# Routing groups of two batches, the first norm finished by the tenth step, and the residual sum one step earlier

**Profiler page.** How to read it: one execution, slowest core, us unless ns; L and a number is a source line. 1 busy time by engine, 2 the same in 40 slices (tenths; PEclk the granted TensorE clock), 3 DMA queues, 4 the chain that set the end, 5 groups by cost and what they waited for, 6 DMA issues and landing times.

```text
span 200.7 us, 4713 instructions
## 1 busy us (share of the span) xinstructions
PE 164.0 (82%) x1169; PEld 138.4 (69%) x1169; DVE 134.3 (67%) x619; ACT 115.8 (58%) x345; POOL 130.4 (65%) x186
## 2 busy tenths in 40 slices
PE   5868999999999999740710689999999999999910
PEld 2357777877667787520200479999999999999910
DVE  3778889989899899998301465676676576674110
ACT  4788899898887897420000175665666566566400
POOL 4563943578878877887751333767867676787640
PEclk9999999999999999998585559999999999999995
DMA  3999230000001001101111222322212220001000
GB/s 100 302 447 423 102 100 0 2 30 28 27 27 31 27 28 30 40 32 35 53 53 40 56 64 59 94 75 72 72 54 75 67 69 36 39 22 44 34 4 0
DMA packets 10137, 14.50 MB, mean 72 GB/s; under 512 B 2217, under 2 KB 8235, under 8 KB 9726
## 3 DMA queue, kind: packets, MB, share of 16 engines
q1 hardware_dynamic: 7328, 9.16, 14.1%
q0 software_dynamic: 2416, 4.77, 6.9%
q10 hardware_dynamic: 366, 0.27, 0.5%
HBM read 9.42 MB, written 5.22 MB: 73 GB/s over the span
## 4 chain that ended last, share of the span: by engine, by line
PE 44%; POOL 19%; issue 13%; DVE 11%; DMA 4%; ACT 3%; SPq 1%; POOLq 1%; ACTq 0%; DVEq 0%
PE bank L639 18%; POOL expert_rows L394 10%; PE bank L629 9%; PE banks_kv L629 9%; POOL resid L432 3%; POOL rstd L404 2%; DMA x_sb<-x 2%; POOL rstd L443 2%; PE banks_kv L546 1%; DVE stat L850 1%; DMA expert_rows<-rows,pos 1%; DVE rows L956 1%; PE banks_kv L623 1%; PE bank L623 1%; PE banks_proj L602 1%
## 5 line engine op out<-in xcount | busy, mean ns | idle before, releaser
L461 POOL DMA_INDIRECT out<-done,got x39 | 39.5, 1012 | 12.5 <-issue 9.8
L639 PE MATMUL bank<-w_sb,hid 128*128 x312 | 42.2, 280 | 0.0
L639 PEld LDWEIGHTS bank<-w_sb,hid 128*128 128x128 f32 x312 | 38.8, 196 | 0.4 <-issue 0.3
L394 POOL DMA_INDIRECT expert_rows<-rows,pos x32 | 32.1, 1002 | 9.1 <-issue 8.5
L1090 DVE SCALAR_TENSOR_TENSOR done<-bank,gate,got 128x128 f32<-128x128 f32 x39 | 13.6, 348 | 15.9 <-PE bank L639 15.7
L629 PE MATMUL banks_kv<-got_T,w_tile 128*128 128x128 f32 x160 | 22.4, 286 | 0.3 <-ACT got_T L758 0.3
L629 PE MATMUL bank<-got_T,w_tile 128*128 128x128 f32 x152 | 21.1, 284 | 0.8 <-ACT got_T L758 0.8
L629 PEld LDWEIGHTS banks_kv<-got_T,w_tile 128*128 128x128 f32 x160 | 20.6, 202 | 0.5 <-ACT got_T L758 0.5
L629 PEld LDWEIGHTS bank<-got_T,w_tile 128*128 128x128 f32 x152 | 19.3, 199 | 1.2 <-ACT got_T L758 1.2
L754 ACT ACTIVATE hid<-banks_kv 128x512 f32<-128x512 f32 x20 | 11.9, 597 | 11.8 <-PE banks_kv L629 11.8
L602 PE MATMUL banks_proj<-wpj,attnT 128*128 128x265 f32 x64 | 18.7, 386 | 0.0
(11 more groups left out here) (169 smaller groups left out, 400.8 us busy)
## 6 DMA issues: line engine op xcount, KB each, us to landing
w_sb<-w SPq DMA_DIRECT2D x2, 2048.0 KB, 15.3
got<-expert_rows SPq DMA_DIRECT2D x39, 65.0 KB, 1.9
x_sb<-x SPq DMA_DIRECT2D x1, 1024.0 KB, 8.5
out<-done,got POOLq DMA_INDIRECT x39
expert_rows<-pad_rows POOLq DMA_DIRECT2D x1, 520.0 KB, 5.7
x_sb<-x SPq DMA_DIRECT2D x1, 512.0 KB, 6.4
expert_rows<-rows,pos POOLq DMA_INDIRECT x32, 2.4
x_sb<-x SPq DMA_DIRECT2D x2, 128.0 KB, 3.6
```

What stands on the lines that cost most here:

```text
L394: g.indirect_dma_start(out=rows_dram, in_=rows[:, b, t, :], out_offset=bass.IndirectOffsetOnAxis(ap=pos[:, b, t:t + 1], axis=0), in_offset ...
L461: g.indirect_dma_start(out=out, out_offset=bass.IndirectOffsetOnAxis(ap=got[:, t9, TOKEN:TOKEN + 1].bitcast(I32), axis=0), in_=done[:, t9, ...
L639: mm = t_.matmul(y_ps[h], hid[:, h, c, :], w2_sb[:, bass.ds(expert * HID + P * c, P)], start=c == 0, stop=c == CH - 1)
```

**Timings so far.**

| | us |
|---|---|
| median of 3 runs | 203.26 (202.7 to 204.04) |
| the profiled execution's own time | 202.42 |
| its span in the profile | 200.7 |
| PE busy | 164.0 (82%) |
| DVE busy | 134.3 (67%) |
| ACT busy | 115.8 (58%) |
| POOL busy | 130.4 (65%) |
| last scatter starts at | 103.19 |

**Task.**

```python
def attn(x):            # x is the normed H (no scale), 16 heads of 8
    qkv = x @ W_qkv.T + b_qkv
    q, k = elu(q) + 1, elu(k) + 1
    kv = einsum('bhnd,bhnv->bhdv', k, v); k1 = k.sum(n)
    out = (q @ kv) / clip(sum(q * k1), 1e-6)
    out = out @ W_proj.T + b_proj
    return layernorm(out) * gamma + beta + x      # the residual is the normed input

def ffn(x):             # x normed, 8 experts, hidden 512
    top_vals, top_idx = top_k(x @ Wr, 2)
    w = softmax(top_vals)[:, 0]                   # only the best expert's output is used
    return w * (gelu(x @ W1[top_idx[:, 0]]) @ W2[top_idx[:, 0]])

x = H
x = x + attn(layernorm(x))
x = x + ffn(layernorm(x))
```

**Change tried.** Three things, all in pass 1:

- Groups for the routing are of two batches (the last two of one), nine in place of eight. The first batch is scattered in step 9 and the last in step 24, one step earlier each. In step 21 the two scatters stand ahead of the power for the last batch, in all others behind it.
- Statistics of the first norm are taken for one batch a step up to step 5 and in step 9, and for two in steps 6, 7, 8 and 10; the powers follow in steps 3, 5, 6, 7, 8 and 10, the last for three batches.
- The residual sum on GpSimd handles batch s-4 in place of s-5; ScalarE restores the normed input (xx) of batch s-3 in place of s-4, from step 7 on at the same place in the step and before that at its end. Some constants are written in step 5 in place of 4.

```diff
@@ -50,12 +50,15 @@
     BQ, BKV, BPJ, BIASW = 0, D, D + KVW, D + KVW + PJW
 
 
-    GROUPS = [(0, 3), (3, 6), (6, 8), (8, 10), (10, 12), (12, 14), (14, 15), (15, 16)]
+    GROUPS = [(b, b + 2) for b in range(0, NB - 2, 2)] + [(NB - 2, NB - 1), (NB - 1, NB)]
     PT = TB * max(hi - lo for lo, hi in GROUPS)
     GROUP_OF_LAST = {hi - 1: n for n, (lo, hi) in enumerate(GROUPS)}
     assert GROUPS[-1][1] == NB
 
-    NORMS = [(0, 1), (1, 2), (2, 3)] + [(b, min(b + 2, NB)) for b in range(3, NB, 2)]
+    NORMS = [(0, 1), (1, 2), (2, 3), (3, 5), (5, 7), (7, 9), (9, 11), (11, 13), (13, NB)]
+
+    STATISTICS = {0: (0, 1), 1: (2,), 2: (3,), 3: (4,), 4: (5,), 5: (6,), 6: (7, 8), 7: (9, 10),
+                  8: (11, 12), 9: (13,), 10: (14, 15)}
 
     rows_dram = nc.dram_tensor("expert_rows", [E * REGION, ROW], F32, kind="Internal").ap()
 
@@ -103,7 +106,7 @@
         tile_no = sb("tile_no", [P, 1])
         tile_end = sb("tile_end", [P, 1])
         pad_rows = sb("pad_rows", [P, ROW])
-        neg_half = sb("neg_half", [P, 2 * TB])
+        neg_half = sb("neg_half", [P, 3 * TB])
 
 
         x_sb = sb("x_sb", [P, NB, SEQ])
@@ -120,7 +123,7 @@
         rows = sb("rows", [P, NB, TB, ROW])
         pos = sb("pos", [P, NB, TB], I32)
 
-        stat1 = sb("stat1", [P, 2, TB, 6])
+        stat1 = sb("stat1", [P, 4, TB, 6])
         xn = sb("xn", [P, 4, TB, D])
         xx = sb("xx", [P, 2, TB, D])
         resid = sb("resid", [P, 4, TB, D])
@@ -261,9 +264,9 @@
         def normalised_for(b):
             return next(n for n, (lo, hi) in enumerate(NORMS) if lo <= b < hi)
 
-        def norm_of(last):
-
-            return next((n for n, (lo, hi) in enumerate(NORMS) if hi - 1 == last), None)
+        def norms_after(s):
+
+            return [n for n, (lo, hi) in enumerate(NORMS) if hi - 1 in STATISTICS.get(s, ())]
 
 
         SCATTERS = {s: [] for s in range(NB + LAG + 3)}
@@ -398,7 +401,18 @@
                  .then_inc(S["scattered"], 16)
 
             def step(s, at):
-                b5, b6 = at(5), at(6)
+                b4, b6 = at(4), at(6)
+
+                def scatters_of_step():
+                    for n, b in SCATTERS[s]:
+                        if b == GROUPS[n][0]:
+                            pool.wait_ge(S["pos_done"], n + 1)
+                            pool.wait_ge(S["diff_done"], n + 1)
+                            pool.sem_inc(S["passed_gate"], 1)
+                        for t in range(TB):
+                            scatter(b, t)
+                if b6 == NB - 1:
+                    scatters_of_step()
                 if b6 is not None:
                     pool.wait_ge(S["moments2_done"], b6 + 1)
                     g.tensor_tensor(rstd2[:, b6, :], var_eps2[:, b6, :], neg_half[:, 0:TB], ALU.pow)\
@@ -413,35 +427,29 @@
                     write_padding()
                 if s == 2:
                     number_tokens()
-                if s == 4:
+                if s == 5:
                     more_constants()
-                for n, b in SCATTERS[s]:
-                    if b == GROUPS[n][0]:
-                        pool.wait_ge(S["pos_done"], n + 1)
-                        pool.wait_ge(S["diff_done"], n + 1)
+                if b6 != NB - 1:
+                    scatters_of_step()
+                if b4 is not None:
+                    if b4 == 0:
+                        pool.wait_ge(S["affine_in"], 32)
+                    if b4 >= 4:
+                        pool.wait_ge(S["x1_done"], b4 - 3)
                         pool.sem_inc(S["passed_gate"], 1)
-                    for t in range(TB):
-                        scatter(b, t)
-                if b5 is not None:
-                    if b5 == 0:
-                        pool.wait_ge(S["affine_in"], 32)
-                    if b5 >= 4:
-                        pool.wait_ge(S["x1_done"], b5 - 3)
-                        pool.sem_inc(S["passed_gate"], 1)
-                    pool.wait_ge(S["xx_done"], b5 + 1)
-                    g.tensor_tensor(resid[:, b5 % 4, :, :], xx[:, b5 % 2, :, :],
+                    pool.wait_ge(S["xx_done"], b4 + 1)
+                    g.tensor_tensor(resid[:, b4 % 4, :, :], xx[:, b4 % 2, :, :],
                                     beta_b[:, :].unsqueeze(1).to_broadcast([P, TB, D]), ALU.add)\
                      .then_inc(S["resid_done"], 1)
-                for n in (norm_of(0), norm_of(1)) if s == 0 else (norm_of(s + 1),):
-                    if n is not None:
-                        lo, hi = NORMS[n]
-                        half = neg_half[:, 0:TB * (hi - lo)].rearrange("p (b t) -> p b t", t=TB)
-                        pool.wait_ge(S["moments1_done"], hi)
-                        g.tensor_scalar_add(var_eps1[:, lo:hi, :], moments1[:, lo:hi, :, 1], LN_EPS)\
-                         .then_inc(S["eps1_added"], 1)
-                        pool.wait_ge(S["eps1_added"], n + 1)
-                        g.tensor_tensor(rstd1[:, lo:hi, :], var_eps1[:, lo:hi, :], half, ALU.pow)\
-                         .then_inc(S["rstd1_done"], 1)
+                for n in norms_after(s):
+                    lo, hi = NORMS[n]
+                    half = neg_half[:, 0:TB * (hi - lo)].rearrange("p (b t) -> p b t", t=TB)
+                    pool.wait_ge(S["moments1_done"], hi)
+                    g.tensor_scalar_add(var_eps1[:, lo:hi, :], moments1[:, lo:hi, :, 1], LN_EPS)\
+                     .then_inc(S["eps1_added"], 1)
+                    pool.wait_ge(S["eps1_added"], n + 1)
+                    g.tensor_tensor(rstd1[:, lo:hi, :], var_eps1[:, lo:hi, :], half, ALU.pow)\
+                     .then_inc(S["rstd1_done"], 1)
             pass_1(step)
 
             def step(s, at):
@@ -678,8 +686,19 @@
                 a.copy(bias_m[64:65, PJ], bias_r[64:65, PJ]).then_inc(S["proj_m_done"], 1)
                 a.copy(bias3[32:33, PJ], bias_r[32:33, PJ]).then_inc(S["proj_const"], 1)
 
+            def restore(b):
+
+                act.wait_ge(S["xn_done"], b + 1)
+                act.wait_ge(S["grow1_done"], normalised_for(b) + 1)
+                if b >= 2:
+                    act.wait_ge(S["resid_done"], b - 1)
+                for t in range(TB):
+                    i = a.activation(xx[:, b % 2, t, :], xn[:, b % 4, t, :], ACT.Identity,
+                                     bias=moments1[:, b, t, 0:1], scale=grow1[:, b, t:t + 1])
+                i.then_inc(S["xx_done"], 1)
+
             def step(s, at):
-                b1, b2, b3, b4, b5, b6 = at(1), at(2), at(3), at(4), at(5), at(6)
+                b1, b2, b3, b5, b6 = at(1), at(2), at(3), at(5), at(6)
                 if b6 is not None:
                     h = b6 % 2
                     act.wait_ge(S["proj_in_ps"], b6 + 1)
@@ -687,15 +706,8 @@
                         i = a.activation(squares[:, h, t, :], proj_ps[t][:, O_:O_ + D + 1], ACT.Square,
                                          scale=D ** -0.5, accum_out=var_eps2[:, b6, t:t + 1])
                     i.then_inc(S["moments2_done"], 1)
-                if b4 is not None:
-                    act.wait_ge(S["xn_done"], b4 + 1)
-                    act.wait_ge(S["grow1_done"], normalised_for(b4) + 1)
-                    if b4 >= 2:
-                        act.wait_ge(S["resid_done"], b4 - 1)
-                    for t in range(TB):
-                        i = a.activation(xx[:, b4 % 2, t, :], xn[:, b4 % 4, t, :], ACT.Identity,
-                                         bias=moments1[:, b4, t, 0:1], scale=grow1[:, b4, t:t + 1])
-                    i.then_inc(S["xx_done"], 1)
+                if s >= 7 and b3 is not None:
+                    restore(b3)
                 if b3 is not None:
                     h = b3 % 2
                     act.wait_ge(S["kv_in_ps"], b3 + 1)
@@ -734,6 +746,8 @@
                     projection_bias_high()
                 if s == 4:
                     projection_bias_low()
+                if s < 7 and b3 is not None:
+                    restore(b3)
             pass_1(step)
 
             act.wait_ge(S["ffn_in"], 32)
@@ -844,16 +858,16 @@
                 for c, (first, _) in enumerate(X_CHUNKS):
                     if b == first:
                         dve.wait_ge(x_in[c], 16)
-                if b >= 2:
-                    dve.wait_ge(S["moments1_done"], b - 1)
+                if b >= 4:
+                    dve.wait_ge(S["moments1_done"], b - 3)
                 for t in range(TB):
-                    i = v.bn_stats(stat1[:, b % 2, t, :], x_tile(b, t))
+                    i = v.bn_stats(stat1[:, b % 4, t, :], x_tile(b, t))
                 i.then_inc(S["stats1_done"], 1)
 
             def aggregate(b):
                 dve.wait_ge(S["stats1_done"], b + 1)
                 for t in range(TB):
-                    i = v.bn_aggr(moments1[:, b, t, :], stat1[:, b % 2, t, :])
+                    i = v.bn_aggr(moments1[:, b, t, :], stat1[:, b % 4, t, :])
                 i.then_inc(S["moments1_done"], 1)
 
             def per_expert(a):
@@ -897,7 +911,7 @@
 
```

(14 more changed lines are left out.)

**Predicted.** The prediction took GpSimd to bound pass 1 from its first scatter on, with pass 2 waiting for the last scatter. Its terms, -2.4 - 1.6 + 1.9 = -2.1 us, took 203.26 to 201.2 us; range 198.8 to 203.6.

**After the run.** Run time went down by 1.4%.

| | before | after |
|---|---|---|
| median, us | 203.63 (202.70 to 204.04, 4 runs) | 200.26 (199.78 to 200.63, 4 runs) |
| ratio, 95% interval | | 0.9857 (0.9820 to 0.9894) |
| the profiled execution's own time, us | 202.42 | 200.63 |
| its span, us | 200.7 | 198.9 |
| POOL busy, us | 130.4 | 130.1 |

A forecast was written before the change was run, and what follows sets the result against it.

The forecast's parts named there:

- The forecast's first term: End of pass 1: the scatter queue begins and ends a step earlier, 11.1 us against 13.5 from step 21, 2.4 us gained.
- the forecast's picture: Pass 1: GpSimd has hardly a gap from its first scatter to the last at 103.19 us, and is half idle before.
- the powers of the first norm as a gain of 1.6 us: Steps 11, 13, 14: powers leave GpSimd's full queue, 2.7 of 3.7 us gained; step 10's power gives back 1.1.
- the earlier statistics as the source of a loss of 1.9: Before step 10: VectorE's earlier statistics and a routing group closing sooner add 3 us of work, 1.9 us taken as lost.
- The three terms: Pass 1: 1.9 us lost to VectorE's load, 1.6 gained by moved powers, 2.4 gained by the earlier scatter queue.
- the second: Steps 11, 13 and 14 of pass 1: powers of the first norm leaving GpSimd's full queue gain 1.6 us.
- the third: End of pass 1: the scatter queue, beginning and ending a step earlier, gains 2.4 us.
- The residual sum's earlier place: GpSimd in pass 1: the sum keeps its cost when placed earlier, so it was given no gain.
- The feared side: Pass 1: missing powers gain nothing, load before step 9 counts fully, last batch's power delays routing and scatters; about 204.5 us.

**Why the prediction was right, and which of its terms were wrong.**

The time was forecast at 201.2 us from 203.26, faster by 2.1; measured were 200.26 from 203.63, faster by 3.4. Below, "power" is the small GpSimd operation that ends a norm, "the last power" is that of the last batch's second norm, in step 21, and a step begins at its power of the second norm.

**The main cause: two scatters have moved from the end of pass 1 into a step in which GpSimd was idle.** With the routing groups of two batches, and the scatters of step 21 ahead of the last power, but norms and residual sum as before, the kernel took 199.72 us, a ratio of 0.9812 (0.9773 to 0.9851) to the kernel before. With the whole change except that order it took 201.06 us, ratio 0.9884 (0.9840 to 0.9929), so 2.5 us of gain are there without the order; the 0.8 us between this and 200.26 would be the order's, but the intervals overlap. The forecast's first term, that the queue of scatters begins and ends a step earlier and 2.4 us are gained behind the last power, is this cause. As a price for the end of pass 1 it was too small: from the start of step 20 to the last scatter the changed kernel takes 13.20 us in place of 16.73, 3.5 us less. Two scatters of 1.28 us are 2.6 of that; the rest is the residual sum (0.74 us), which has left step 20, and the gap ahead of the last power (0.24 us), both of which count only since two ready scatters stand ahead of that power.

**Why the end is where a scatter costs in full.** Pass 2 gathers only when all scatters have landed, and behind the last power GpSimd does nothing but scatters, 1.28 us each from start to start. The Trainium skill, "DMA: Bandwidth & Descriptors", section "SWDGE vs HWDGE vs iDMA", says that for a DMA issued from GpSimd a core of GpSimd itself computes the descriptors in software. The trace is in keeping with that: each scatter holds the engine for 0.97 to 1.13 us. The last scatter lands 2.31 us after it starts (2.39 before). The Trainium skill, "DMA: Bandwidth & Descriptors", section "Anatomy of one DMA — SWDGE (gpsimd) path", gives such a transfer a fixed cost of about 2.0 us, most of it the receipt from the memory written; the 2.31 are near that, and the change leaves that part as it was.

**Why the new place costs almost nothing, and that it must be such a place.** In step 9 of the kernel before GpSimd idles 0.92 us waiting for moments and 1.12 us waiting for squares. Put there with the groups of two, two scatters make the step 0.64 us longer (5.43 us against 4.79). By step 20 that is made up too, in step 10, where GpSimd had waited 0.40 us for squares, and in step 13, where its first scatter had waited 0.80 us and now waits 0.20. So the forecast's picture, a queue that is full from its first scatter and half idle ahead of it, held in the main, but the queue had these two gaps. When instead the kernel before scattered one batch more in step 13, two scatters behind that 0.80 us wait and not in it, the step grew by 2.55 us. None of it was made up: in the trace the last scatter came 2.14 us later, and the median stayed at 203.49 us (ratio 1.0010), though two scatters fewer stood behind the last power there too. A shorter end alone is no gain; it has to be paid for with idle time. Part of that trace's delay is a secondary effect: while the four scatters ran, TensorE was busy 0.24 of 2 us, its granted clock then fell to 0.50, and a step two later took 1.00 us more.

**The step that failed: the powers of the first norm as a gain of 1.6 us, and the earlier statistics as the source of a loss of 1.9.** With the earlier statistics and powers alone the kernel took 203.79 us, ratio 1.0002 (0.9972 to 1.0032), and the changed kernel with them put back where they were took 199.74, ratio 0.9814: they are worth nothing in either direction. The gain: from step 10 to step 20 the changed kernel takes 44.82 us in place of 45.85, 1.0 us less and not 1.6, and with the norms put back it takes 44.78, so this 1.0 us is not the powers' at all; with the groups alone it is 44.79. Most of these steps stay near 4.5 us without a power in them, with GpSimd waiting about 0.55 us for squares. The loss: step 10 begins 2.25 us later, 1.82 of it not the input's, which is near the 1.9. But with the norms put back it is 1.75 us. The extra statistics start step 9 0.94 us later, and the power that has left step 9 gives 0.87 of it back, which the forecast didn't count. The forecast laid the loss on VectorE's statistics and on the routing group that closes sooner; with the groups alone step 10 begins 0.97 us later, two scatters in step 9 included, with the residual sum alone 0.33 us. It also read 0.48 us of idle time on VectorE in a stretch of 10 us as that of one step, where the stretch holds more than two. The three terms, behind the input, came to +1.8, -1.0 and -3.5 us where +1.9, -1.6 and -2.4 were forecast. That the second was too large and the third too small is luck, and it kept the sum inside the range.

**The residual sum's earlier place, given nothing, is worth nothing alone.** At that place alone the kernel took 204.06 us, ratio 1.0016 (0.9983 to 1.0048). ScalarE restores one batch more ahead of its first squares, so GpSimd's first power of the second norm comes 0.75 us later, of which 0.37 are left at step 10. And the 1.0 us that the sum and the gap leave in step 20 only becomes waiting: GpSimd stands 1.68 us before the last power, the other 0.68 us being a projection at a lower clock. The order of step 21, scatters ahead of the power, fills that wait: with the power first again in the changed kernel, GpSimd stood 1.44 us there and the last scatter was 1.42 us later relative to step 20.

**The feared side.** That the last batch's power, behind two scatters, would hold up the routing until scatters wait for it didn't happen: its row numbers are there at 96.75 us (the last number's operation starts at 96.59), and its first scatter starts at 99.60. That a load ahead of step 10 would count in full did not happen either: of the 2.25 us half was made up by step 14.

**Why the medians moved more than the traces.** The medians lie 3.4 us apart, the traced executions 1.8. In the traced execution of the kernel before, TensorE's clock held at 1.00 until the last projection of pass 1 was over, and that projection, from the copy ahead of it to the squares behind, took 1.78 us. In each of the seven other kernels' traces it fell to 0.50 before the end of it, and the stretch took 2.13 to 2.85 us. Where the last power stands first in step 21, as in the kernel before, all scatters behind it wait for that. In the changed kernel, at 2.84 us, the two scatters ahead cover it, and the power starts without a wait. So some of the 1.6 us may be executions of the kernel before in which the clock fell sooner than in the traced one; each kernel has only one trace, so this is argued and not shown.

**What was lost on the way.** Of 2.31 us at the last scatter 1.8 reach the end: the first gather takes 0.20 us longer to land and VectorE stands 0.36 us longer ahead of its second operation of pass 2. The cause stays open. A fetch of instructions is not seen there: the only packet of the instruction queue in that part of the trace lies between 107.7 and 108.0 us, behind the wait (106.55 to 106.99).

**What to carry to other kernels.**

When one engine's queue ends a stage, look for the step in which that engine idles, and move work from behind its last wait into that idle time; the same move into a full step gives back all it saves. In an in-order queue put work that is ready ahead of an operation that still has to wait, above all the last one: it also covers a wait that is longer in some executions than in others. A power or a sum taken out of a step is no gain where another engine's round sets the step's length, and the load that its earlier place puts on an engine is paid at once. Before you give a delay to a cause, take the kernel with only that part put back and compare the same step in both.

**What the runs showed of the hardware.**

- One kernel's times spread with TensorE's granted clock, but not by it alone. Of 23 runs of the kernel before in one session, the five at a mean clock of 0.928 or 0.929 took 202.32 to 202.67 us and the seven at 0.913 to 0.915 took 203.56 to 204.74; yet one at 0.910 took 202.32 and one at 0.919 took 202.35. The spread of single runs, 1.3% (202.32 to 204.88), is nearly as large as the effect of the change.
- The clock falls to 0.50 (1.2 GHz) at the passage between the passes and is at 1.00 (2.4 GHz) again only some 10 us after the first transpose of pass 2 (before: transpose at 110.42, 0.50 in 115 to 120 us, 0.60 in 120 to 121, 1.00 from 121 on). At the end of pass 1 it first falls at different points in the eight traces, from about 1 us behind the start of step 20 (groups of two with norms and sum as before) to 7 us behind it (the kernel before).
- A delay of GpSimd in the middle of pass 1 stays: 2.55 us more in step 13 were still there seven steps later, and 1.0 us more with them, from a stretch in which TensorE, idle for 2 us by the delay, ran at 0.50. This is so although GpSimd itself waits 0.55 us for squares in some of these steps.
